# Attention on one core: rows of maxima transposed six steps ahead of their group instead of four, maxima computed 14 steps ahead instead of 12, one transpose of x a step later

## The chip, the cores and the metric

The kernel runs on one core of a Trainium2 chip. The metric is the device time in microseconds (us) of one execution; smaller is better. An engine works through its own list of instructions in order: TensorE (PE; its weight loads are shown as PEld), VectorE (DVE), ScalarE (ACT), GpSimd (POOL) and SyncE (SP), which here only issues DMAs. They wait for each other through semaphores.

## The reference, cut to what matters

Two transformer blocks run one after the other on x of 4 batches x 512 tokens x 288 channels, with 16 heads of 18 channels. The attention of one block is

```python
qkv = (h @ w_qkv + b_qkv).reshape(B, N, 3, nh, hd).transpose(2, 0, 3, 1, 4)
q, k, v = (qkv[0], qkv[1], qkv[2])
attn = jax.nn.softmax(jnp.einsum('bhqd,bhkd->bhqk', q, k) * hd ** (-0.5), axis=-1)
o = jnp.einsum('bhqk,bhkd->bhqd', attn, v).transpose(0, 2, 1, 3).reshape(B, N, C)
o = o @ w_proj + b_proj
x = x + g_msa[:, None, :] * o
```

Block 0 also normalises q and k by head, and has a plain MLP behind its attention; block 1 has four MLP experts, all of them computed and weighted by a top-2 gate. Only the attention of the two blocks is touched by the change.

## The kernel before, in words

The program is: a setup, attention of block 0, its MLP, attention of block 1, its MLP. Attention is one schedule of numbered steps n, written out by hand. A batch is 32 steps, step 32b+8g+u belonging to batch b, group g of four heads (0 to 3) and u from 0 to 7 (four tiles of 128 queries, two pairs of heads each). So step 0 is the first step of batch 0, and the last is 127; "a group" below is 8 steps, and a place in it is n modulo 8.

At step n PE issues, in this order: two exp scores of step n (line 540, into `ps_e`, three banks), which ACT turns into probabilities (L693); two max scores of step n + MAX_LEAD (L551, into `ps_m`), over which DVE takes the row maxima in one reduce (L870); every second step the four products with V (L568, into `ps_o`); and then what tables of offsets put on that step. A max score waits until the reduce of the step before has read `ps_m`, so maxima go round a loop PE, DVE, PE.

The tables, each with an offset that holds for every batch (add 32b):

- `ROWS_AT[g]`: PE transposes the 8 x 2 columns of maxima of group g (L577); ACT copies them to `neg_rows` one step later (L758); SP writes them two steps later with two DMAs as a row of the stack `STK` (L1090). The first exp score of group g, at 8g, waits for that row.
- `QKV_AT`: the qkv product of a later batch, 14 matmuls in two halves of 7 (L619). For batches 2 and 3 the halves fall on steps 4 to 30 and 36 to 62, always on places 4 and 6 of a group. No qkv product stands on a step past 62.
- `QK_AT`: transposes of q and k (L527), at places 7 and 1; ACT copies them (L751, L748), POOL splits them (L955, L1023), and SP issues six DMAs for each side into `STK` (L1082), three steps behind the transposes. The first max score of group g waits for these loads.
- `OUT_AT`: transposes of a group's output (L527 on `OT`), at place 3; DVE divides them by the sums one step later, behind the reduce of that step (L904, L906, `normalise_out`).
- `XT_AT`: transposes of the normalised x (L527 on `xn`), which DVE modulates a step later (L879); `OT_AT`, `PROJ_AT`: transposes and projection of the attention output.

All of these tables' PSUM tiles share two banks, `ps_x`, which are handed out in turn by the order of the uses in time (`SharedBanks`): each use takes the bank of the use before the last, and PE waits until the engine that reads that one has freed it:

```python
        plan = [(("mx", g), ROWS_AT[g]) for g in range(NG)]
        plan += [(("out", g), OUT_AT[g]) for g in range(NG)]
...
        n = self.order[use]
        return n % 2, n // 2 + 1
...
                k, turn = BANKS.at(*use)
                if turn > 1:
                    pe.wait_ge(free[k], turn - 1)
```

DVE's list of a step begins with the reduce of maxima, then come `normalise_out`, `gated`, `modulate` and the head variances. SP's list of a step begins with the row of maxima and goes on with the stack loads.

Of the kernel before, what the change touches and what calls it, by code (L numbers as in the profile page):

```python
# [21 lines left out]
NG = NH // HG  # L22
# [45 lines left out]
class AttentionWeights:  # L68


    def __init__(self, ctx, sem, sb, L, S):
        l = L["l"]
        self.l = l
        self.loads = []
        self.tiles = []
        for name, cols, bias, dst in (("w_qkv", 3 * C, "b_qkv", S["Wqkv"]),
                                      ("w_proj", C, "b_proj", S["Wproj"]),
                                      ("w_gate", 4, None, S["Wgate"])):
            if name in L:
                raw = sb(ctx, f"raw_{name}{l}", [P, 2, cols], F32)  # L80
                rest = sb(ctx, f"raw_{name}_rest{l}", [P, cols], F32)
                rows = BIAS_ROWS if bias else 3 * CR
                self.tiles.append((dst, raw, rest, rows, cols))
                self.loads.append((raw[:, :, :], L[name][0:2 * P, :].rearrange("(k p) n -> p k n", p=P)))
                for r in range(3):
                    self.loads.append((rest[CR * r:CR * r + CR, :], L[name][2 * P:C, :]))
                if bias:
                    self.loads.append((rest[3 * CR:BIAS_ROWS, :], L[bias].partition_broadcast(2)))
        if l == 0:
            self.mean = sb(ctx, f"head_mean{l}", [P, 3, 2 * NH], F32)  # L90
            self.centred = sem(f"centred{l}")
        self.weights_in = sem(f"weights_in{l}")
        self.hi_step = sem(f"hi_step{l}")
        self.lo_step = sem(f"lo_step{l}")
# [247 lines left out]


SPLITS = 3
MAX_LEAD = 12
NORM_AT = -75
XT_AT = [-70, -70, -67]
QKV_AT = [-60 + 8 * i + 2 * h for i in range(TB) for h in range(2)]
QK_AT = [[8 * g - 25 + 2 * s for s in range(2)] for g in range(NG)]
ROWS_AT = [8 * g - 4 for g in range(NG)]  # L350
VALUES_AT = [[8 * g + 3 + 2 * i for i in range(TB)] for g in range(NG)]
OUT_AT = [8 * g + 11 for g in range(NG)]
OT_AT = [40, 40, 42]
# [5 lines left out]
def due(n, offset):  # L359


    b, rest = divmod(n - offset, TILES_A_BATCH)
    return b if rest == 0 and 0 <= b < B else None


class SharedBanks:


    def __init__(self):
        plan = [(("mx", g), ROWS_AT[g]) for g in range(NG)]  # L370
        plan += [(("out", g), OUT_AT[g]) for g in range(NG)]
        plan += [(("ot", c), OT_AT[c]) for c in range(3)]
        plan += [(("proj", i), PROJ_AT[i]) for i in range(TB)]
        plan += [(("xt", c), XT_AT[c]) for c in range(3)]
        plan += [(("qkv", i, h), QKV_AT[2 * i + h]) for i in range(TB) for h in range(2)]
# [18 lines left out]
def attention(nc, sem, sb, pb, L, S):  # L394
# [10 lines left out]
    with ctx:  # L405
# [91 lines left out]
        def step_of(n):  # L497


            b, u = divmod(n, TILES_A_BATCH)  # L500
            return (b, *divmod(u, STEPS)) if 0 <= b < B else None
# [10 lines left out]
        def _(pe):  # L512
# [30 lines left out]
            def max_scores(n, b, g, u):  # L543
                i, pr = divmod(u, 2)
                if u == 0:
                    pe.wait_ge(loaded[g], LOADS * (b + 1))
                if n >= 1:
                    pe.wait_ge(max_done, n)
                for jl in range(2):
                    rows = slice(64 * jl, 64 * jl + M_ROW)  # L550
                    mm = pe.matmul(ps_m[:, jl, :], STK[g][rows, 0, pr, P * i:P * i + P],  # L551
                                   STK[g][rows, 1, pr, :], start=True, stop=True)
                    mm.then_inc(max_full, 1)
# [80 lines left out]
            for n in range(FIRST_STEP, LAST_STEP + 1):  # L634
                now, ahead = step_of(n), step_of(n + MAX_LEAD)
                if now:
                    exp_scores(n, *now)
                if ahead:
                    max_scores(n + MAX_LEAD, *ahead)
                for g in range(NG):  # L640
# [4 lines left out]
                for g in range(NG):  # L645
                    b = due(n, ROWS_AT[g])
                    if b is not None:
# [13 lines left out]
                for c in range(3):  # L661
                    b = due(n, XT_AT[c])
                    if b is not None:
# [14 lines left out]
        def _(act):  # L678
# [99 lines left out]
            for n in range(FIRST_STEP, LAST_STEP + 1):  # L778
                for g in range(NG):
                    b = due(n, ROWS_AT[g] + 1)  # L780
                    if b is not None:
# [35 lines left out]
        def _(dve):  # L817
# [44 lines left out]
            def maxima(n, b, g, u):  # L862
                i, pr = divmod(u, 2)
                group = b * NG + g
                if u == 0 and group >= 2:
                    bb, gg = before(*before(b, g))
                    k, turn = BANKS.at("mx", gg, bb)
                    dve.wait_ge(full[k], turn)
                dve.wait_ge(max_full, 2 * n + 2)
                dve.reduce_max(neg_max[:, group % 2, :, pr, i:i + 1], ps_m[:, :, :], AX, negate=True  # L870
                               ).then_inc(max_done, 1)
# [54 lines left out]
            for n in range(FIRST_STEP, LAST_STEP + 1):  # L926
                ahead = step_of(n + MAX_LEAD)
                if ahead:
                    maxima(n + MAX_LEAD, *ahead)
                for g in range(NG):  # L930
# [7 lines left out]
                for c in range(3):  # L938
                    b = due(n, XT_AT[c] + 1)
                    if b is not None:  # L940
# [12 lines left out]
        def _(pool):  # L953
# [86 lines left out]
            for n in range(FIRST_STEP, LAST_STEP + 1):  # L1040
# [16 lines left out]
                for c in range(3):  # L1057
                    b = due(n, XT_AT[2] + 2 + c)
                    if b is not None:
# [17 lines left out]
        def _(sp):  # L1077
# [20 lines left out]
            for n in range(FIRST_STEP, LAST_STEP + 1):  # L1098
                for g in range(NG):
                    b = due(n, ROWS_AT[g] + 2)  # L1100
                    if b is not None:
# [646 lines left out]
```

## Time and profile before

| | |
|---|---|
| time, median of 3 runs | 1577.99 us (1575.3 to 1578.88) |
| time of the profiled execution | 1571.89 us |
| its span, first to last instruction | 1569.9 us |
| PE busy | 1294.1 us, 82% of the span |
| DVE busy | 835.0 us, 53% |
| ACT busy | 594.6 us, 38% |
| POOL busy | 404.9 us, 26% |
| mean granted clock of PE | 0.887 of full speed |

PE is the busiest engine, but its busy time is made of stages with different limits. The granted clock has two levels here, 0.5 (1.2 GHz) and 1.0 (2.4 GHz); a mean between them says how a stretch was split.

### The profile page before, as it was taken

How to read it: one execution, taken by the hardware profiler on the slowest of the kernel's cores; microseconds unless marked ns; L12 is line 12 of the kernel's file. 1: busy time of each engine (PE TensorE's matmuls, PEld its weight loads, DVE VectorE, ACT ScalarE, POOL GpSimd, SP SyncE). 2: the span in 40 equal slices, each digit the busy share in tenths (PEclk: the TensorE clock that was granted, in tenths of full speed). 3: DMA queues.
4: the chain of work that ended last, by engine and by line, in shares of the span. 5: the costliest groups of instructions: out<-in, count | busy, mean ns of one | idle time of the engine just before them, and what ended most of it. 6: DMA issues, size and time to landing. Idle time of an engine off the chain costs nothing. (4 is left out here: it accounts for less than half of the span.)

```text
span 1569.9 us, 19484 instructions
## 1 busy us (share of the span) xinstructions
PE 1294.1 (82%) x7033; PEld 896.7 (57%) x7033; DVE 835.0 (53%) x1377; ACT 594.6 (38%) x1117; POOL 404.9 (26%) x385
## 2 busy tenths in 40 slices
PE   6458889898938994668888998499895995999998
PEld 1434334433326994544444333388795985888997
DVE  2426465566438655045555665265757557445445
ACT  2223466556633321215555666343321221122221
POOL 1454244342136003223241431320425005000000
PEclk9666899989968997858999999789987998999999
DMA  6011101111022000011111110220012001000000
GB/s 206 16 38 53 46 29 53 43 51 57 1 73 63 1 1 16 10 59 47 46 46 46 48 61 9 72 65 1 28 49 76 0 0 46 1 0 0 15 15 30
DMA packets 36556, 59.47 MB, mean 38 GB/s; under 512 B 5791, under 2 KB 19604, under 8 KB 36482
## 3 DMA queue, kind: packets, MB, share of 16 engines
q1 hardware_dynamic: 36482, 58.50, 11.3%
q8 instruction: 44, 0.72, 0.2%
q14 instruction: 30, 0.25, 0.1%
HBM read 27.49 MB, written 2.41 MB: 19 GB/s over the span
## 5 line engine op out<-in xcount | busy, mean ns | idle before, releaser
L870 DVE TENSOR_REDUCE neg_max_a<-ps_m 128x2 f32<-128x1024 f32 x256 | 313.8, 1226 | 277.4 <-PE ps_m L551 277.2
L1614 PE MATMUL ps_y<-W_m,HHI_m 128*128 128x288 f32 x1440 | 299.3, 301 | 40.0 <-DVE HLO_m L1504 39.7
L1598 PE MATMUL ps_h<-XS_m,W_m 128*128 (+3 forms) x1260 | 321.3, 400 | 4.9 <-DVE W_m L1432 4.9
L693 ACT ACTIVATE probs_a<-ps_e 128x512 f32<-128x512 f32 x512 | 272.4, 596 | 124.0 <-PE ps_e L540 123.2
L1364 ACT ACTIVATE G_m<-ps_h,b1T 128x512 f32<-128x512 f32 x180 | 123.4, 689 | 463.4 <-PE ps_h L1598 461.5
L1614 PEld LDWEIGHTS ps_y<-W_m,HHI_m 128*128 128x128 f32 x1440 | 242.0, 193 | 59.3 <-DVE HLO_m L1504 47.3
L1598 PEld LDWEIGHTS ps_h<-XS_m,W_m 128*128 128x128 f32 (+1 forms) x1260 | 233.8, 192 | 48.4 <-issue 5.3
L1614 PE MATMUL ps_y<-W_m,HLO_m 128*128 128x288 f32 x720 | 215.1, 299 | 0.0
L1502 DVE CAST HHI_m<-G_m 128x512 fp32r<-128x512 f32 x180 | 87.1, 484 | 227.9 <-ACT G_m L1364 227.7
L619 PE MATMUL ps_x<-Wqkv,XS_a 128*128 128x432 f32 (+1 forms) x448 | 132.4, 454 | 51.2 <-DVE ON_a L906 26.7
L551 PE MATMUL ps_m<-STK 54*128 54x512 f32 x512 | 126.8, 492 | 54.5 <-DVE neg_max_a L870 35.2
L540 PE MATMUL ps_e<-STK 55*128 55x512 f32 x512 | 157.2, 516 | 16.4 <-ACT probs_a L693 11.9
L1504 DVE TENSOR_TENSOR HLO_m<-G_m,HHI_m 128x512 fp32r<-128x512 f32 x180 | 143.5, 797 | 6.2
L619 PEld LDWEIGHTS ps_x<-Wqkv,XS_a 128*128 128x128 f32 (+1 forms) x448 | 103.6, 242 | 70.5 <-DVE ON_a L906 24.7
L568 PE MATMUL ps_o<-probs_a,V_a 128*19 128x512 f32 x1024 | 143.4, 634 | 0.0
L1614 PEld LDWEIGHTS ps_y<-W_m,HLO_m 128*128 128x128 f32 x720 | 138.5, 192 | 0.0
L540 PEld LDWEIGHTS ps_e<-STK 55*128 55x128 f32 x512 | 61.7, 194 | 119.7 <-ACT probs_a L693 68.0
L551 PEld LDWEIGHTS ps_m<-STK 54*128 54x128 f32 x512 | 53.8, 207 | 94.1 <-DVE neg_max_a L870 63.7
L955 POOL TENSOR_SCALAR src_a<-qkt_a 72x512 fp32r<-72x512 f32 x64 | 39.5, 617 | 200.7 <-ACT qkt_a L751 163.2
L1023 POOL TENSOR_TENSOR src_a<-qkt_a,src_a 72x512 fp32r<-72x512 f32 x64 | 81.5, 1274 | 5.3
L734 ACT ACTIVATE QK_a<-ps_x 128x432 f32<-128x432 f32 x32 | 17.0, 531 | 127.1 <-PE ps_x L619 127.1
L1310 POOL TENSOR_TENSOR XS_m<-xt_m,XS_m 128x512 fp32r<-128x512 f32 x16 | 24.1, 1509 | 153.7 <-ACT XS_m L1343 153.7
(173 smaller groups left out, 1151.1 us busy)
## 6 DMA issues: line engine op xcount, KB each, us to landing
STK<-src_a SPq DMA_DIRECT2D x384, 72.0 KB
raw_m<-in_L_cond_w SPq DMA_DIRECT2D x18, 576.0 KB, 4.0
X<-in_x SPq DMA_DIRECT2D x1, 2304.0 KB, 14.4
gates<-mod_rows SPq DMA_DIRECT2D x4, 576.0 KB, 4.0
out<-X SPq DMA_DIRECT2D x4, 576.0 KB, 3.0
raw_m<-in_L_cond_w SPq DMA_DIRECT2D x14, 144.0 KB, 2.6
wm_s<-in_L_cond_w_mod SPq DMA_DIRECT2D x1, 1728.0 KB
wm_s<-in_L_cond_w_adaln SPq DMA_DIRECT2D x1, 1728.0 KB
```

Of the source, the lines that this page charges most:

```text
L540: pe.matmul(ps_e[:, e % E_RING, :], STK[g][rows, 1, pr, P * i:P * i + P], STK[g][rows, 0, pr, :], start=True, stop=True).then_inc(exp_full, 1)
L551: mm = pe.matmul(ps_m[:, jl, :], STK[g][rows, 0, pr, P * i:P * i + P], STK[g][rows, 1, pr, :], start=True, stop=True)
L568: mm = pe.matmul(ps_o[32 * j:32 * j + HD + 1, :], V[:, b % 3, i, HG * g + j, :], probs[:, (TB * (b * NG + g) + i) % 3, pr, jl, :], start=( ...
L619: mm = pe.matmul(ps[:, 0:HALF], XS[0:r, x, P * i:P * i + P], Wqkv[0:r, w, HALF * h:HALF * h + HALF], start=(n == 0), stop=(n == len(PAIRS) ...
L693: act.activation(probs[:, tile % 3, pr, jl, :], ps_e[:, e % E_RING, :], ACT.Exp, scale=SCALE).then_inc(exp_done, 1)
L870: dve.reduce_max(neg_max[:, group % 2, :, pr, i:i + 1], ps_m[:, :, :], AX, negate=True).then_inc(max_done, 1)
L1023: pool.tensor_tensor(src[:, lo, :], qkt[:, side, :], f(src[:, hi, :]), ALU.subtract).then_inc(src_done, 1)
L1364: act.activation(G[:, c % 3, :], ps_h[:, c % 3, :], ACT.Gelu_apprx_tanh, bias=S["b1T"][l][:, NHC * e + c:NHC * e + c + 1]).then_inc(gelu_d ...
L1502: dve.tensor_copy(HHI[:, c % 3, :], G[:, c % 3, :]).then_inc(h_hi, 1)
L1504: dve.tensor_tensor(HLO[:, c % 3, :], G[:, c % 3, :], f(HHI[:, c % 3, :]), ALU.subtract).then_inc(h_lo, 1)
L1598: mm = pe.matmul(ps_h[:, c % 3, :], W1[e % n_slots][0:r, w, P * c:P * c + P], XS[0:r, x, bass.ds(b * NB, NB)], start=(m == 0), stop=(m == ...
L1614: mm = pe.matmul(ps_y[:, k, 0:C], h[:, c % 3, cols], w2[:, w, c, :], start=(c == 0 and m == 0), stop=(c == NHC - 1 and m == 2))
```

## The change

Three tables get other numbers. The maxima run 14 steps ahead of their exps instead of 12. The rows of maxima are transposed at 8g-6 instead of 8g-4, copied at 8g-5 and written at 8g-4. The second of the three transposes of x moves from -70 to -69. No instruction is added or removed; the order of the uses of the two `ps_x` banks follows from the tables.

```diff
 SPLITS = 3
-MAX_LEAD = 12
+MAX_LEAD = 14
 NORM_AT = -75
-XT_AT = [-70, -70, -67]
+XT_AT = [-70, -69, -67]
 QKV_AT = [-60 + 8 * i + 2 * h for i in range(TB) for h in range(2)]
 QK_AT = [[8 * g - 25 + 2 * s for s in range(2)] for g in range(NG)]
-ROWS_AT = [8 * g - 4 for g in range(NG)]
+ROWS_AT = [8 * g - 6 for g in range(NG)]
 VALUES_AT = [[8 * g + 3 + 2 * i for i in range(TB)] for g in range(NG)]
 OUT_AT = [8 * g + 11 for g in range(NG)]
```

The first place is PE's list in the attention of block 0, from the end of step 18 (place 2) through step 20 (place 4) to step 21, before. `ps_m` are max scores, `ps_e` exp scores, `ps_o` products with V; `ps_x` is the pair of shared banks.

```order
L551 MATMUL ps_m<-STK_0 128x512 x2
L540 MATMUL ps_e<-STK_0 128x512 x2
L551 MATMUL ps_m<-STK_0 128x512 x2
L568 MATMUL ps_o<-probs_a,V_a 19x512 x4
L527 MATMUL ps_x<-ident,OT_a 128x128 x4
L540 MATMUL ps_e<-STK_0 128x512 x2
L551 MATMUL ps_m<-STK_0 128x512 x2
L577 MATMUL ps_x<-ident,neg_max_a 16x128
L619 MATMUL ps_x<-Wqkv,XS_a 128x432 x7
L540 MATMUL ps_e<-STK_0 128x512 x2
```

The same stretch of PE's list, now:

```order
L551 MATMUL ps_m<-STK_0 128x512 x2
L577 MATMUL ps_x<-ident,neg_max_a 16x128
L540 MATMUL ps_e<-STK_0 128x512 x2
L551 MATMUL ps_m<-STK_0 128x512 x2
L568 MATMUL ps_o<-probs_a,V_a 19x512 x4
L527 MATMUL ps_x<-ident,OT_a 128x128 x4
L540 MATMUL ps_e<-STK_0 128x512 x2
L551 MATMUL ps_m<-STK_0 128x512 x2
L619 MATMUL ps_x<-Wqkv,XS_a 128x432 x7
L540 MATMUL ps_e<-STK_0 128x512 x2
```

The transpose of the maxima has moved from between the output transposes and the qkv product to ahead of both. By the rule of the two banks the qkv product took the bank of the output transposes before, and takes that of the maxima now.

The second place is SP's list in the same attention, its beginning and its end, as a difference.

```order
-L1082 DMA STK_0<-src_a 18x2x512 x36
+L1082 DMA STK_0<-src_a 18x2x512 x30
 L1090 DMA STK_0<-neg_rows_a 1x8x128 x2
 L1082 DMA STK_0<-src_a 18x2x512 x12
```

Each pair of row DMAs now stands ahead of the second side's six loads of that step, where it stood behind them.

The third place is PE's list ahead of the first exp score, from the first max score on.

```order
-L551 MATMUL ps_m<-STK_0 128x512 x2
+L551 MATMUL ps_m<-STK_0 128x512 x6
 L619 MATMUL ps_x<-Wqkv,XS_a 128x432 x7
 L551 MATMUL ps_m<-STK_0 128x512 x4
```

Two more steps of max scores stand ahead of the first qkv product there; at the other end the last two steps of max scores are missing, so two more steps consist of exp scores alone.

## Rows read from the trace of the kernel before

**Rows 1.** Stretches of the span: length, busy us by engine (instructions), clock, DMA.
```profile
107.90:137.80 29.90, 23.99 (x79) 14.49 (x79) 16.77 (x16) 5.85 (x13) 12.19 (x14) 0.58 0.16 60
137.80:306.20 168.40, 145.89 (x762) 69.67 (x761) 96.88 (x109) 95.20 (x198) 66.24 (x68) 0.87 0.12 43
...
865.50:961.20 95.70, 85.80 (x511) 35.81 (x509) 63.78 (x65) 61.98 (x124) 36.11 (x36) 1.00 0.13 48
961.20:986.10 24.90, 22.74 (x139) 9.37 (x135) 7.88 (x12) 17.87 (x35) 0.00 (x0) 1.00 0.01 1
```

**Rows 2.** Who waited for the tile ON: engine, tile, line, us, times.
```profile
  PE ps_x L619: 26.7, 14
```

**Rows 3.** PE in time, block 1, steps 12 and 13.
```profile
731.79 0.50 PE L540 MATMUL ps_e<-STK 55*128 55x512 f32 x2
...
732.46 0.28 PE L577 MATMUL ps_x<-ident,neg_max_a 128*16 128x128 f32 x1
734.60 1.65 PE L619 MATMUL ps_x<-Wqkv,XS_a 128*128 128x432 f32 x7 [1.87 <-DVE ON_a L906]
736.18 0.50 PE L540 MATMUL ps_e<-STK 55*128 55x512 f32 x2
...
737.84 0.50 PE L540 MATMUL ps_e<-STK 55*128 55x512 f32 x2
```

**Rows 4.** DVE in time, the same stretch.
```profile
732.67 1.23 DVE L870 TENSOR_REDUCE neg_max_a<-ps_m 128x2 f32<-128x1024 f32 x1 [1.09 <-PE ps_m L551]
...
734.09 0.46 DVE L906 TENSOR_TENSOR ON_a<-ps_x,rden_a 128x288 f32<-128x288 f32 x1
736.99 1.23 DVE L870 TENSOR_REDUCE neg_max_a<-ps_m 128x2 f32<-128x1024 f32 x1 [2.44 <-PE ps_m L551]
```

**Rows 5.** PE in time, block 1, steps 20 and 21.
```profile
750.65 0.50 PE L540 MATMUL ps_e<-STK 55*128 55x512 f32 x2
...
753.46 2.16 PE L619 MATMUL ps_x<-Wqkv,XS_a 128*128 128x432 f32 x7 [1.86 <-DVE ON_a L906]
755.55 0.79 PE L540 MATMUL ps_e<-STK 55*128 55x512 f32 x2
...
758.19 0.50 PE L540 MATMUL ps_e<-STK 55*128 55x512 f32 x2
```

**Rows 6.** PE in time, block 1, steps 67 to 70, without a qkv product.
```profile
870.90 0.50 PE L540 MATMUL ps_e<-STK 55*128 55x512 f32 x1 [0.32 <-ACT probs_a L693]
...
873.70 0.49 PE L540 MATMUL ps_e<-STK 55*128 55x512 f32 x2
...
875.85 0.50 PE L551 MATMUL ps_m<-STK 54*128 54x512 f32 x2 [0.42 <-DVE neg_max_a L870]
...
877.26 0.50 PE L540 MATMUL ps_e<-STK 55*128 55x512 f32 x2
```

**Rows 7.** PE in time: exp scores that waited for a row of maxima.
```profile
158.64 0.50 PE L540 MATMUL ps_e<-STK 55*128 55x512 f32 x2 [1.30 <-DMA STK<-neg_rows_a]
...
881.90 0.50 PE L540 MATMUL ps_e<-STK 55*128 55x512 f32 x2 [0.31 <-DMA STK<-neg_rows_a]
```

**Rows 8.** Stretches: steps 8 to 15 of block 0, then of block 1.
```profile
158.64:182.55 23.91, 21.18 (x92) 9.05 (x92) 11.09 (x11) 10.92 (x22) 4.47 (x5) 0.71 0.10 37
723.65:742.50 18.85, 15.74 (x94) 7.24 (x93) 10.43 (x10) 11.05 (x23) 3.78 (x4) 1.00 0.14 49
```

**Rows 9.** PE in time, block 0: max scores ahead of the first exp.
```profile
111.42 0.79 PE L551 MATMUL ps_m<-STK 54*128 54x512 f32 x2
113.57 0.80 PE L551 MATMUL ps_m<-STK 54*128 54x512 f32 x2 [1.35 <-DVE neg_max_a L870]
```

**Rows 10.** SP's DMA issues in time, blocks 0 and 1.
```profile
156.11 1.36 SPq L1090 DMA_DIRECT2D STK<-neg_rows_a  x2
...
932.81 10.80 SPq L1082 DMA_DIRECT2D STK<-src_a  x12
```

**Rows 11.** PE in time, block 1: the first max score behind those last loads.
```profile
954.31 0.39 PE L551 MATMUL ps_m<-STK 54*128 54x512 f32 x2
```

## The prediction, made before the changed kernel ran

> **What bounds the kernel now.** I read the stretches first [rows 1], to split attention into its stages: the 12 steps of maxima ahead of the first exp (29.90 us in block 0), steps 0 to 63 with a qkv product on places 4 and 6 (168.40 us in block 0), the following 48 steps without one (64 to 111, 95.70 us in block 1, clock 1.00), and the last 16 steps, of which 12 hold no maxima (24.90 us). The MLPs and the setup contain nothing that is moved. PE is busy for 145.89 of 168.40 us in the second stage, but at a clock of 0.87, and DVE and ACT for under 60% of it. So PE's list bounds this stage, by its work and by the waits inside it.
>
> Then I looked for the waits that end last on PE there. The qkv product waits for DVE's `ON` 14 times, 26.7 us in all [rows 2]: 7 groups in each block, steps 12, 20, ..., 60. The timeline shows the mechanism. At step 12 the transpose of maxima (732.46) goes through at once, and the qkv product behind it sits idle for 1.87 us [rows 3]. It needs the `ps_x` bank that the output transposes filled a step earlier, and DVE frees it only behind the reduce of the same step: 1.23 us of reduce from 732.67, reciprocal, `ON` of 0.46 us from 734.09 [rows 4]. So PE stands in its own list behind a max score whose reduce has just begun.
>
> A step pair without this product, steps 68 and 69, takes 873.70 to 877.26, 3.56 us, with PE waiting for the reduce of maxima (0.42) [rows 6]. This is the second limit, the loop of maxima, and the floor for every pair.
>
> **The change, part by part.** *The bank order.* With rows at place 2 the uses in time are k transposes (1), maxima (2), output (3), qkv (4), qkv (6), q transposes (7). The qkv product at place 4 now takes the bank of the maxima, which ACT reads at place 3, a whole step ahead of it. The output's bank goes to the second qkv product at place 6, two steps behind DVE's read. I went through the whole order of both kernels for uses whose bank is freed only in the same step. Of the 14 such waits on `ON`, 12 vanish. The two that stay are at step 28 of each block: transposes of x stand at 26 and 27, so the parity is another one there, and qkv still gets the output's bank.
>
> Term 1: 12 waits of 1.87 us [rows 3] are 22.4 us.
>
> Term 2: the transpose of maxima itself, 0.28 us [rows 3], leaves the pair at place 4 and goes in ahead of the exp scores at place 3, where PE idles 0.32 us for ACT anyway [rows 6]. 12 x 0.28 = 3.4 us; without that cover, nothing. I take 3.
>
> Term 3: the clock. Steps 12 and 13 of block 1 last from 731.79 to 737.84, 6.05 us, with qkv at 1.65 us [rows 3]. Steps 20 and 21 have the same list and the same wait, but take 750.65 to 758.19, 7.54 us: after the idle 1.86 us seven qkv matmuls take 2.16, exp scores 0.79 instead of 0.50 [rows 5]. So such a pair runs partly at 1.2 GHz, and this costs 1.49 us. Of the 12 pairs, three have the qkv product at 1.65 us like the one and nine at more like the other; 9 x 1.49 = 13.4 us. Where no such wait stands, block 1 keeps a clock of 1.00 for 95.70 us [rows 1]. Bounds: 0 if the clock falls as before, and 12 x 1.49 = 17.9 if more of the stage speeds up with it. I take 10, three quarters of 13.4, since other short waits stay. The Trainium skill (TensorE: Matmul & The Clock Gate, section "A second HAM failure mode: psum-queue depth-cycling") says that short idles of PE between groups of matmuls, as PSUM banks are cycled, make the clock swing between its levels. By that rule nearly all of term 3 would come back, and the trace agrees in that the slow stretches sit on these waits.
>
> A pair then lasts 6.05 - 1.87 - 0.28 = 3.9 us, above the floor of 3.56 [rows 6], so the loop of maxima takes nothing back. DVE has room too: reduce, reciprocal and `ON` are done about 2 us behind the max score [rows 4], before the next max score is issued behind a qkv product of 1.65.
>
> *The rows' lead.* Four steps are now left between the row's DMA and its exp, where two were. Before, step 8 of block 0 waited 1.30 us for its row and another step 0.31 [rows 7], since SP came to the row only at 156.11, behind the second side's stack loads [rows 10]. The first came with a slow stretch: steps 8 to 15 took 23.91 us at clock 0.71 in block 0, 18.85 us at 1.00 in block 1 [rows 8]. Term 4: the waits are 1.6 us; of the other 5.06 - 1.3 = 3.8 us, 1.5 belong to term 3, so up to 2.3 remain. I take 3 in all, bounds 1 and 4.
>
> *Maxima 14 ahead.* Two steps of maxima alone are added ahead of the first exp. No other work stands on those steps, and the loads that release the first max score come no earlier. In this stage a step of maxima without anything beside it takes 113.57 - 111.42 = 2.15 us [rows 9], so the first exp comes 4.3 us later. Behind, two steps that held both scores now hold exps alone. A step with both takes 95.70/48 = 2.0 us; the last 16 steps are 4 with both and 12 with exps alone, so one of these takes (24.90 - 4 x 2.0)/12 = 1.4 [rows 1]. That gives back 1.2 us. Term 5: 4.3 - 1.2 = 3.1 us a block, +6.2; bounds +5.6 (a max step costs the same wherever it stands, so only two exp steps of 1.4 a block are added at the end) and +8.6 (nothing given back).
>
> *SP and the loads.* Row DMAs, two of 0.68 us, go ahead of the second side's six loads, and a group's first max score comes two steps earlier. In block 1 the last loads were issued by 943.61 and their max score came at 954.31, 10.7 us later [rows 10, 11]; that is the narrowest but for the first groups of each block, which the first steps of maxima cover. Less two steps of 2.0 us and 1.4 us of row DMAs, 5 us remain, of which landing takes part. Cost 0. The row's copy is ready before SP reaches it: ACT does it at the top of place 3.
>
> *One transpose of x later.* At step 27 the output transposes no longer wait for the modulated x, the moved transpose does instead, behind 0.6 us of other work. 0, give or take 1 us.
>
> **Sum.** -22.4 - 3 - 10 - 3 + 6.2 = -32.2 us. The profiled execution, 1571.9 us, becomes 1539.7. That execution was 6.1 us below the median of the runs shown, so for the median I take 1578.0 - 32.2 = 1546 us.
>
> **The rivals.**
> A: only the waits go, the clock keeps falling as often as before (terms 2 and 3 are 0, term 4 is 1, term 5 is 8.6): -22.4 - 1 + 8.6 = -14.8, 1563 us. For it: other waits of PE stay, and the stage ahead of the first exp is at 0.58 anyway [rows 1]. Against it: the 1.00 of the stage without such waits.
> B, slower: the stack loads become late. The point from which it decides is the roughly 3 us that are left once landing is taken from the 5 us. If SP stands at the row for a copy that ACT makes two steps later than I think (4 to 5 us), each of 28 groups would start its maxima about 2 us late: +56 - 32.2 = +24, 1602 us. Against it: ACT's copy is at the top of its step, ahead of the exps.
> C: the freed time turns into waits for maxima, as if the floor of a pair in this stage were not 3.56 but near 6 us, because DVE's `normalise_out` now delays the reduce of the next step. Then only terms 4 and 5 count: -3 + 6.2 = +3.2, 1581 us. Against it: the next reduce started 2.44 us after DVE went idle [rows 4].
>
> **How the numbers follow.** My forecast has a chance of 0.78, A 0.11, B 0.05, C 0.06. The forecast's own bounds are -22.4 - 3.4 - 17.9 - 4 + 5.6 = -42, 1536 us, and, with term 2 at 0, term 3 at 4 and term 4 at 1, -22.4 - 4 - 1 + 6.2 = -21, 1557. A lies at 1563. The range over 8 in 10 is 1534 to 1564, which takes in A and some 2 us for the spread of the runs (1575 to 1579 before) at the low end. 0.2%, 3 us, is about what a measurement of this kernel can tell from no change. Faster holds my forecast, A and a little of the others: 0.89; same 0.04; slower 0.07.
>
> **What would show each step.** Term 1: the waits of the qkv product for `ON` fall from 14 to 2, at step 28 of each block. Terms 1 to 3: the groups with qkv shrink from about 20 us to about 17, and the clock of steps 0 to 63 rises from 0.87 to above 0.93. Term 4: no exp score waits for a row. Term 5: the stretch from the first max score to the first exp grows by about 4 us, that from the last max score to the end of the exps by about 2.7. B would show as max scores waiting for stack loads, C as longer waits of max scores for the reduce at places 5 and 6. A clock that falls in the groups as before would make it A.

## The result, and the profile after

| | before | changed |
|---|---|---|
| first measurement, median | 1576.64 us (1575.25 to 1578.88, 4 runs) | 1529.06 us (1524.96 to 1536.87, 4 runs) |
| profiled execution | 1571.89 us | 1536.87 us |

The ratio is 0.9703 [0.9661, 0.9744]: 3.0% faster, some 47 us. I had forecast 1546 us (1534 to 1564). The direction was right, the size was too small by a third, and the time lies below the range. The profiled execution, on the other hand, came to 1536.9 where the sum had said 1539.7. That looks like a hit, but is none: more was gained in the attention stages than forecast, a longer setup and a longer end of the program hid it in this execution, and executions of the changed kernel differ by more than 10 us.

The stages first; these rows answer to [rows 1]: length, busy us (instructions) of PE, PEld, DVE, ACT and POOL, granted clock, DMA share, GB/s. Of block 0, the stretch before the first exp, steps 0 to 63 and 64 to 111; then the same of block 1.

```profile
113.00:146.10 33.10, 26.02 (x81) 15.21 (x81) 19.88 (x21) 5.84 (x13) 12.15 (x14) 0.55 0.15 54
146.10:289.70 143.60, 135.21 (x762) 64.33 (x761) 97.19 (x109) 94.44 (x198) 66.17 (x68) 0.94 0.14 51
289.70:391.00 101.30, 91.18 (x512) 37.77 (x511) 67.19 (x70) 63.16 (x126) 38.33 (x38) 0.93 0.13 45
655.30:689.70 34.40, 27.42 (x81) 16.23 (x81) 18.47 (x17) 5.75 (x13) 8.54 (x11) 0.52 0.14 52
689.70:830.30 140.60, 132.01 (x763) 63.05 (x761) 86.91 (x85) 91.86 (x190) 46.92 (x51) 0.96 0.14 52
830.30:925.00 94.70, 85.63 (x510) 35.88 (x509) 63.82 (x65) 61.90 (x124) 36.05 (x36) 1.00 0.13 48
```

Steps 0 to 63 fell from 168.4 to 143.6 us in block 0 and from 161.3 to 140.6 in block 1, and their clock rose from 0.87 and 0.90 to 0.94 and 0.96. The stretch before the first exp grew by 3.2 and 3.6 us. Steps 64 to 111 moved by 1 us in either block.

The wait of the qkv product for DVE's `ON`, who waited and how often; it answers to [rows 2]:

```profile
  PE ps_x L619: 4.0, 2
```

The 14 waits have become 2, of 2.0 us each. PE in time, block 1, from the end of step 10 to step 14, against [rows 3]:

```profile
713.61 0.40 PE L551 MATMUL ps_m<-STK 54*128 54x512 f32 x2
713.94 0.28 PE L577 MATMUL ps_x<-ident,neg_max_a 128*16 128x128 f32 x1
...
716.86 0.66 PE L527 MATMUL ps_x<-ident,OT_a 128*128 128x128 f32 x4
717.44 0.50 PE L540 MATMUL ps_e<-STK 55*128 55x512 f32 x2
717.78 0.40 PE L551 MATMUL ps_m<-STK 54*128 54x512 f32 x2
718.11 1.65 PE L619 MATMUL ps_x<-Wqkv,XS_a 128*128 128x432 f32 x7
...
721.35 0.51 PE L540 MATMUL ps_e<-STK 55*128 55x512 f32 x2
```

The qkv product follows its max score without a gap, and the pair takes 717.44 to 721.35, 3.91 us. DVE meanwhile, against [rows 4]:

```profile
718.25 1.23 DVE L870 TENSOR_REDUCE neg_max_a<-ps_m 128x2 f32<-128x1024 f32 x1 [1.02 <-PE ps_m L551]
719.39 0.25 DVE L904 RECIPROCAL rden_a<-ps_x 128x16 f32<-128x16 f32 x1
719.67 0.46 DVE L906 TENSOR_TENSOR ON_a<-ps_x,rden_a 128x288 f32<-128x288 f32 x1
720.50 1.23 DVE L870 TENSOR_REDUCE neg_max_a<-ps_m 128x2 f32<-128x1024 f32 x1 [0.37 <-PE ps_m L551]
```

The same three operations now run beside the qkv product; DVE still waits 0.37 us for the next max score, so it is not late. At step 28, where the wait stays, PE in time, block 1:

```profile
750.42 0.66 PE L527 MATMUL ps_x<-ident,OT_a 128*128 128x128 f32 x4
751.66 0.63 PE L527 MATMUL ps_x<-ident,xn_a 128*128 128x128 f32 x4 [0.58 <-DVE xt_a L879]
...
754.96 1.65 PE L619 MATMUL ps_x<-Wqkv,XS_a 128*128 128x432 f32 x7 [2.01 <-DVE ON_a L906]
```

The moved transpose of x waits 0.58 us behind the output's, and the product 2.01 us.

The rows of maxima: no exp score waits for one any more. Before, four did, 3.4 us in all on PE: the two of [rows 7], and the first exp score of step 104 of either block:

```profile
392.20 0.53 PE L540 MATMUL ps_e<-STK 55*128 55x512 f32 x2 [0.88 <-DMA STK<-neg_rows_a]
...
946.18 0.50 PE L540 MATMUL ps_e<-STK 55*128 55x512 f32 x2 [0.88 <-DMA STK<-neg_rows_a]
```

Steps 8 to 15 of block 0 and then of block 1, against [rows 8]:

```profile
166.02:182.79 16.77, 15.85 (x92) 7.24 (x91) 11.09 (x11) 11.12 (x23) 4.92 (x5) 1.00 0.16 58
709.21:726.01 16.80, 15.80 (x92) 7.24 (x91) 10.43 (x10) 11.03 (x23) 3.77 (x4) 1.00 0.15 55
```

Block 0's slow group has gone: 23.9 us became 16.8, at full clock. SP in time, in block 0, against [rows 10]:

```profile
154.15 4.86 SPq L1082 DMA_DIRECT2D STK<-src_a  x6
159.04 1.35 SPq L1090 DMA_DIRECT2D STK<-neg_rows_a  x2
160.85 9.50 SPq L1082 DMA_DIRECT2D STK<-src_a  x7
```

The row of group 1 is issued at 159.04, seven us ahead of its exp at 166.02, behind six loads instead of twelve.

### The profile page after: what moved, and what is told of

The parts are those of the page before. It is cut to its first block and busy times, and to the rows that moved or that the text cites. A ratio compares the mean times of both kernels' runs of the same rounds, so it can differ in the third digit from the quotient of the medians.

```text
span 1534.9 us, 19484 instructions
## 1 busy us (share of the span) xinstructions
PE 1283.9 (84%) x7033; PEld 890.2 (58%) x7033; DVE 833.5 (54%) x1377; ACT 593.0 (39%) x1117; POOL 404.6 (26%) x385
## 5 line engine op out<-in xcount | busy, mean ns | idle before, releaser
L540 PE MATMUL ps_e<-STK 55*128 55x512 f32 x512 | 153.4, 502 | 12.0 <-ACT probs_a L693 11.0
L619 PE MATMUL ps_x<-Wqkv,XS_a 128*128 128x432 f32 (+1 forms) x448 | 125.6, 436 | 29.1 <-POOL XS_a L977 22.5
L568 PE MATMUL ps_o<-probs_a,V_a 128*19 128x512 f32 x1024 | 139.2, 617 | 0.0
L619 PEld LDWEIGHTS ps_x<-Wqkv,XS_a 128*128 128x128 f32 (+1 forms) x448 | 99.4, 232 | 51.4 <-POOL XS_a L977 24.1
```

The lines of the kernel that those rows point to most:

```text
L540: pe.matmul(ps_e[:, e % E_RING, :], STK[g][rows, 1, pr, P * i:P * i + P], STK[g][rows, 0, pr, :], start=True, stop=True).then_inc(exp_full, 1)
L568: mm = pe.matmul(ps_o[32 * j:32 * j + HD + 1, :], V[:, b % 3, i, HG * g + j, :], probs[:, (TB * (b * NG + g) + i) % 3, pr, jl, :], start=( ...
L619: mm = pe.matmul(ps[:, 0:HALF], XS[0:r, x, P * i:P * i + P], Wqkv[0:r, w, HALF * h:HALF * h + HALF], start=(n == 0), stop=(n == len(PAIRS) ...
```

## The experiments

Ratios are to the kernel before, which ran beside each. The stages are those of each kernel's profile. Two theories were to be told apart: *bank order* (the waits of the qkv product for `ON`, and the slow clock behind them, make the gain, and the lead only costs) and *lead and rows* (the greater distances make it).

**The two kernels again.** No edit.

> The kernel before, once more, for a second profiled execution of it. The first took 1571.9 us, 5 us under its median. If that one was simply a favourable execution (setup until the first max score 107.9 us there, 113.0 us in the changed kernel's), this one takes 1574 to 1579 us, with the surplus in the setup or the MLPs, and the attention stages as in the first: steps 0 to 63 at 168 and 161 us. If the slow stretches of the clock in attention differ from execution to execution, these two stages differ by more than 3 us from the first profile. Ratio 1.000.

> The changed kernel, once more. Its first profiled execution took 1536.9 us and its runs since then 1525 to 1530. If the bank order explains the whole difference (12 step pairs from 7.4 us to 3.9), steps 0 to 63 take at most 144 and 141 us again, and the rest of the gap to 1525 is in block 0's slow groups (steps 24 to 31 at 23.0 us, 64 to 71 at 22.0), which then come out shorter. If it is in setup and MLPs, those change. Ratio about 0.970.

> The changed kernel, a third profiled execution. The stretch from first max score to first exp was 33.1 and 34.4 us at clock 0.55 and 0.52 in its first profile, 30.7 and 30.7 at 0.69 in its second. If the lead's cost hangs on the clock of that stretch, this one is again near 33 to 34 us at a clock under 0.62 or near 31 at about 0.69. If the cost is the added work, it does not follow the clock.

Before: 1.0028 [1.0004, 1.0053], profiled at 1578.8 us. The same kernel thus came out 0.3% off itself, so a difference of that size in the ratios below says little. Its steps 0 to 63 took 168.5 and 161.4 us, as in the first profile to within 0.1; the surplus of 7 us lies in the setup until the first max score (113.0 us instead of 107.9), the stretch behind it (0.7 us) and the end of the program (0.9 us). So the first profile of before had been a favourable execution, almost wholly outside the stages that the change touches.

Changed: 0.9703 [0.9663, 0.9742], and 0.9694 [0.9641, 0.9747]. Its profiles took 1524.7 and 1534.1 us. Where executions differ is seen in the stages; first the second profile, the stretch before the first exp and steps 0 to 63, block 0, then block 1:

```profile
111.40:142.10 30.70, 22.78 (x83) 13.48 (x83) 19.93 (x21) 5.80 (x13) 12.19 (x14) 0.69 0.16 58
142.10:284.10 142.00, 132.60 (x762) 62.60 (x761) 97.17 (x109) 94.42 (x198) 66.17 (x68) 0.96 0.14 51
...
647.20:677.90 30.70, 22.77 (x81) 13.47 (x81) 18.63 (x17) 5.71 (x13) 8.69 (x11) 0.69 0.16 58
677.90:818.00 140.10, 131.15 (x764) 62.52 (x763) 86.77 (x85) 91.88 (x190) 46.74 (x51) 0.98 0.14 52
```

The third profile, the stretch before the first exp of either block:

```profile
110.00:143.10 33.10, 26.06 (x81) 15.21 (x81) 19.86 (x21) 5.84 (x13) 12.13 (x14) 0.55 0.15 54
...
652.30:686.80 34.50, 27.47 (x83) 16.24 (x83) 18.53 (x17) 5.75 (x13) 8.60 (x11) 0.52 0.14 52
```

14 steps of maxima take 30.7 us at a clock of 0.69 and 33.1 to 34.5 at 0.52 to 0.55; 12 steps took 29.9 to 30.8 at 0.57 and 0.58 in the kernel before. So the price of the lead goes with the clock that this stretch is granted, from nothing to 3.6 us a block. The other runs with 14 steps fall into the same two groups: 30.5 to 31.3 us at 0.69 or 0.70, and 33.1 to 34.3 at 0.55 to 0.62. What decides the clock there is not shown: it is the same program, and in `e_rows_late` block 0 took 33.1 us at 0.55 and block 1 30.6 at 0.69 within one execution. No run sets this clock by itself, so that it makes the price is argued from these pairs of numbers.

**The lead alone** (`e_lead14`), on the kernel before:

```diff
-MAX_LEAD = 12
+MAX_LEAD = 14
```

> The kernel before with maxima 14 steps ahead and nothing else. Theory bank order: the 14 waits of the qkv product for ON stay, and only the cost of the lead shows: first max score to first exp 3 to 4 us longer in each block, the end 1 us shorter, together +4 to +6 us, ratio 1.003. Theory lead: the distance of the maxima itself helps PE, the ratio falls below 0.99.

1.0037 [1.0018, 1.0056]. That is 5.8 us slower, but the unchanged kernel measured with it lay at 1.0028, so the time alone doesn't tell a cost from none. The waits for `ON`, who and how often:

```profile
  PE ps_x L619: 25.7, 14
```

They stay, and the stretch before the first exp takes 34.3 and 33.6 us, at clock 0.57 and 0.62, 3 to 4 us more than before. This is as the bank order theory expected: the distance of the maxima by itself brings nothing. It is there for the rows: with 12 steps of lead the last maxima of a group are made at 8g-5, so a transpose of the row at 8g-6 would come before them; with 14 they are made at 8g-7.

**The waits put back** (`e_wait`), on the changed kernel, in the qkv product behind its `fill`:

```diff
                 ps, filled = fill("qkv", i, h, b)
+                out_n = TILES_A_BATCH * b + QKV_AT[2 * i] - 1
+                for g in range(NG):
+                    ob = due(out_n, OUT_AT[g])
+                    if h == 0 and ob is not None:
+                        k, turn = BANKS.at("out", g, ob)
+                        pe.wait_ge(free[k], turn)
```

> The changed kernel with one wait put back: the first half of each qkv product waits until the output's bank of the step before has been read, whichever bank it uses itself. Rows, lead and transposes as changed. Theory bank order: the 14 waits for ON are back, 1.9 us each, with the clock falling behind them; 12 pairs go from 3.9 to between 6 and 7.5 us, so +26 to +42 us against the changed kernel, ratio to the kernel before 0.99 to 1.00. Theory lead and rows: the gain stays, ratio 0.97 to 0.98.

0.9962 [0.9935, 0.9989], 1567.1 us against 1525.9 of the changed kernel measured with it: this wait alone is worth 41 us. It is back at all 14 places, 2.1 us at nearly all of them. PE in time, block 1, steps 12 and 13:

```profile
722.11 0.50 PE L540 MATMUL ps_e<-STK 55*128 55x512 f32 x2
722.45 0.40 PE L551 MATMUL ps_m<-STK 54*128 54x512 f32 x2
724.94 1.62 PE L625 MATMUL ps_x<-Wqkv,XS_a 128*128 128x432 f32 x7 [2.10 <-DVE ON_a L912]
...
728.15 0.51 PE L540 MATMUL ps_e<-STK 55*128 55x512 f32 x2
```

This pair takes 6.04 us, at full clock, as in the kernel before, although the transpose of maxima has left it: the wait has grown from 1.87 to 2.10 us in its place. Steps 20 and 21 took 7.5 again. Over the 12 pairs (steps 12, 20, 36, 44, 52, 60 of both blocks) the time is 88.6 us in both profiles of before, 87.3 here, and 46.8 in all three profiles of the changed kernel. The bank order theory stands. By the ratio some 6 us of the gain, 2 to 10 by its interval, are left with the waits back in; that they are what rows and lead bring net is likely, but not shown by this run.

**The row's DMA late** (`e_rows_late`), on the changed kernel:

```diff
-                    b = due(n, ROWS_AT[g] + 2)
+                    b = due(n, ROWS_AT[g] + 4)
```

> The changed kernel with SP writing the row of maxima at 8g-2 as before, behind the second side's loads; transposes, bank order and lead as changed. This takes the row's lead alone away. Putting back the waits for ON left 8 us of the gain (0.9962); if those come from the row's lead, the exp scores wait for rows again, steps 8 to 15 of block 0 go from 16.8 us back towards 20 or more, and the kernel takes 4 to 8 us more than the changed one, ratio 0.973 to 0.976. If they come from the clock alone, nothing moves: 0.970.

0.9779 [0.9734, 0.9824], about 12 us slower than the changed kernel, more than expected. Eight exp scores wait for their rows, 8.7 us on PE, where in the kernel before four did, 3.4 us. At step 8 of block 0:

```profile
166.90 0.50 PE L540 MATMUL ps_e<-STK 55*128 55x512 f32 x2 [0.86 <-DMA STK<-neg_rows_a]
```

The 12 pairs stay at 46.8 us; the loss shows around steps 8 and 40 of both blocks (steps 39 to 41 take 10.1 us in block 0, 6.3 in the changed kernel). Step 40 has no such wait in the kernel before and 2.4 us of it here. So the row's lead matters more once the pairs are short: PE then comes to the exp sooner, and the old distance of two steps is no longer enough. The two effects are not independent, and a sum of parts measured on the kernel before would miss this one. Steps 64 to 111 lose too: they take 104.2 and 95.8 us, against 98.9 to 101.3 and 94.6 or 94.7 with the row early, and the waits of 0.9 us at step 104 are back in both blocks. So the gain of the changed kernel in these steps is the rows' as well.

**The product moved instead** (`e_qkv5`), on the kernel before:

```diff
-QKV_AT = [-60 + 8 * i + 2 * h for i in range(TB) for h in range(2)]
+QKV_AT = [-60 + 8 * i + 1 + h for i in range(TB) for h in range(2)]
```

> The kernel before with the first half of the qkv product one step later, at place 5, lead 12 and rows at 8g-4 as before. DVE then reads the output a step ahead of it, so the wait for ON goes without any of the three edits of the change. Theory bank order: steps 0 to 63 fall by 15 to 22 us in each block, with no cost of lead, but the product now stands beside V products and next to its second half, so less than the full 42 us: ratio 0.970 to 0.980. Theory lead and rows: within 0.3% of before but for the waits, at most 26 us, ratio 0.985 or more.

0.9853 [0.9824, 0.9883]: 23 us faster than before, without any edit of the change. No product waits for `ON` here. It is less than the bank order theory expected (0.970 to 0.980), and the rival's forecast, 0.985 or more, fits the time too: steps 0 to 63 take 149.9 and 152.0 us, an ordinary group 17.8 us where the changed kernel has 16.8, and steps 24 to 31 of block 1 25.7 us, since the second half of the product now waits for DVE's last modulated x (8.3 us in 4 waits) and the matmuls around it ran slowly (the two halves took 2.87 and 2.44 us; block 0, with the same waits and halves of 1.62 and 1.64, takes 21.5). So the time of this run doesn't tell the theories apart. It does show that a good part of the gain is to be had without lead or rows, by taking the waits for `ON` away in another manner, at a place with waits of its own.

**Less lead** (`e_rows5`), on the changed kernel:

```diff
-MAX_LEAD = 14
+MAX_LEAD = 13
-ROWS_AT = [8 * g - 6 for g in range(NG)]
+ROWS_AT = [8 * g - 5 for g in range(NG)]
```

> The changed kernel with lead 13 and rows of maxima at 8g-5. The maxima's transpose still stands ahead of the output's in its step, so qkv at place 4 gets the maxima's bank, but ACT reads that only in the same step 4, behind its exps of step 3: waits of 0 to 1 us for ACT there. The lead costs half. Theory bank order: 12 pairs between 4 and 5 us, the prologue 2.1 us a block shorter, ratio to before 0.970 to 0.976.

0.9830 [0.9793, 0.9866], outside what was expected. The wait for `ON` stays away at 12 places, and the 12 pairs keep their 3.9 us, less than the 4 to 5 expected. But ACT now waits 39.7 us in 32 waits for the transpose of maxima, which at place 3 stands behind the products with V in PE's list, and seven exp scores wait for their rows, 7.1 us. The bank order has moved too: the row of maxima now follows the projection in its step, and the output transposes at steps 51 and 83 of either block get the projection's bank, which DVE frees only in the same step (2.6 us in 4 waits). PE in time, block 1, step 83:

```profile
893.22 0.63 PE L527 MATMUL ps_x<-ident,OT_a 128*128 128x128 f32 x4 [0.65 <-DVE xn_a L919]
```

So this run is no test of the lead alone. Its profile fell on an execution 16 us above its median, so its stages are not compared. That these waits make the 20 us that it loses to the changed kernel is likely, but none was shown by itself.

**The transposes of x** (`e_xt_orig` and `e_xt_fix`), on the changed kernel:

```diff
-XT_AT = [-70, -69, -67]
+XT_AT = [-70, -70, -67]
```

> The changed kernel with the second transpose of x back at -70. At step 28 the qkv product then no longer gets the output's bank, so that wait (2.0 us) goes, but at step 26 the second transpose of x gets the bank of the maxima transposed in the same step, which ACT reads only a step later, behind its exps: a wait of 1 to 2 us there, in steps -6 and 26. Net within 3 us of the changed kernel, either sign, ratio to before 0.968 to 0.973.

0.9683 [0.9656, 0.9710], 1521.1 us. Taking back this part of the change is no loss. The stages show a gain: against the first profile of the changed kernel the pair of steps 28 and 29 falls from 9.1 (block 0) and 6.6 (block 1) to 4.5 us, and steps 24 to 31 from 23.0 and 20.4 to 19.1 and 19.0, though step 26 is 1.1 us longer. In time the difference to the changed kernel is inside the intervals.

```diff
-XT_AT = [-70, -69, -67]
+XT_AT = [-70, -67, -65]
...
-                    b = due(n, XT_AT[2] + 2 + c)
+                    b = due(n, -65 + c)
```

> The changed kernel with the transposes of x at -70, -67 and -65 (POOL's splits of them stay on their steps). By the bank order no use is left that waits for DVE in its own step. The pair of steps 28 and 29 falls from 9.1 and 6.6 us to about 4.5: 2 to 4 us less in each block, ratio to before 0.966. If the clock in block 0 falls for another reason, only about 1 us each.

0.9599 [0.9573, 0.9625], 1511.0 us, and better than expected. PE in time, block 1, from step 27 into step 29:

```profile
730.39 0.66 PE L527 MATMUL ps_x<-ident,OT_a 128*128 128x128 f32 x4
730.97 0.50 PE L540 MATMUL ps_e<-STK 55*128 55x512 f32 x2
731.31 0.39 PE L551 MATMUL ps_m<-STK 54*128 54x512 f32 x2
731.63 1.65 PE L619 MATMUL ps_x<-Wqkv,XS_a 128*128 128x432 f32 x7
```

No use of the two banks is left whose bank DVE frees in the same step. Steps 24 to 31 take 17.6 us in both blocks, and the stages of steps 0 to 63, block 0 and block 1:

```profile
138.50:275.60 137.10, 130.94 (x762) 62.41 (x761) 97.02 (x110) 94.24 (x198) 65.70 (x68) 0.98 0.15 53
...
670.80:807.40 136.60, 130.69 (x762) 62.58 (x761) 86.78 (x86) 91.73 (x190) 46.35 (x51) 0.98 0.15 53
```

This version beats both kernels.

**The sum into X later** (`e_add_late`), on `e_xt_fix`:

```diff
-                b = due(n, PROJ_AT[TB - 1] + 2)
-                if b is not None:
-                    add_output(b)
+                for late in (2, 5):
+                    b = due(n, PROJ_AT[TB - 1] + late)
+                    if b is not None and (b == 0) == (late == 5):
+                        add_output(b)
```

> The kernel with the transposes of x at -70, -67 and -65, and in addition POOL's sum into X of batch 0 three steps later. In every profile so far a small DVE operation (line 890) takes 2.15 us at step 65 of block 0, against 0.2 elsewhere, while POOL's sum of 2.62 us runs, and steps 64 to 71 take 22 us instead of 16. If the sum holds DVE up, block 0's steps 64 to 111 fall from 102.4 to about 97 us and the ratio from 0.960 to 0.957. If not, no change.

0.9609 [0.9569, 0.9648]: no difference to `e_xt_fix` that could be told, where 0.957 was expected. The stage itself gained, more than expected. DVE in time in `e_xt_fix`, then POOL:

```profile
280.58 2.15 DVE L890 TENSOR_SCALAR h_ve_a<-h_var_a 128x64 f32<-128x64 f32 x1
```

```profile
280.05 2.62 POOL L1031 TENSOR_TENSOR X<-X,xn_a 128x1152 f32<-128x1152 f32 x1 [1.52 <-DVE xn_a L919]
```

Here line 890 across the kernel, with the sum moved (duration in ns, least, median, most):

```profile
L890 DVE TENSOR_SCALAR h_ve_a<-h_var_a x8: 195/196/1149, 70.3 to 280.5; 128x64 f32<-128x64 f32 x8
```

The 2.15 us are gone (the longest, 1.15 us, is one in the setup, as in every run), and block 0's steps 64 to 111 fell from 102.4 to 94.8 us, with the clock at 1.00 instead of 0.92. But the last 16 steps of block 0 took 3.0 us more in this profile, with exp scores at 0.80 us for some steps, and the stretch before the first exp of block 1 2.3 more, at a clock of 0.56 instead of 0.69. So 5.3 of the 7.6 us were lost elsewhere, and the ratio shows no gain. Whether the moved sum brings these slow stretches on, or they differ from execution to execution, is not shown.

## Why the prediction was wrong in size

The mechanism was right in its main part: bank order, the 12 of 14 waits, where the two others stay, pairs of 3.9 us, DVE not late, loads in time. The measured time lies below the range because the slow clock (term 3) and the rows (term 4) were priced too low and the lead (term 5) too high, all three in one direction.

*Terms 1 and 2.* 12 pairs lasted 88.6 us and last 46.8, so terms 1 to 3 together are -41.8, where the sum had -35.4. Idle time and transpose of maxima are one thing and not two: in `e_wait` the pair without the transpose took the same 6.04 us, with a wait of 2.10 us. At full clock, 6.05 us each, 12 pairs would take 72.6 us, 25.8 more than they take now; the sum had 22.4 + 3. That leaves 16.0 us for the slow clock and the longer waits.

*Term 3, the clock, is the step that failed by most.* "I take 10, three quarters of 13.4" against 16.0. The working had 13.4 from nine pairs at 1.49 and left out that the pairs at step 36 took 9.07 and 8.68 us. The quarter was taken off because other short waits stay. They do, 0.37 us for the reduce ahead of step 12 for one, but they cost the pairs no clock: every one of the 12 went to 3.9 us, in all three profiles. The Trainium skill (TensorE: Matmul & The Clock Gate, section "A second HAM failure mode: psum-queue depth-cycling") says that short idles of PE between groups of matmuls, as PSUM banks are cycled, make its clock swing between the two levels. These runs agree: nine of the 12 pairs were slow with the waits, none without them, and nine again where `e_wait` put them back.

*Term 4, the rows, was 3 and is 7.5.* It counted two waits, 1.6 us, where the trace of before has four, 3.4 us: the two at step 104 were overlooked. With the pairs left out, steps 0 to 63 of both blocks fell by another 4.5 us on average of the profiles (329.88 to 283.52 us, less 41.84 for the pairs), of which 3.4 in steps 8 to 15 of block 0. Steps 64 to 111, for which I forecast nothing, gave 3.0, and they are lost again in `e_rows_late`. The term was also priced for the kernel before alone. With the pairs short, the row's lead is worth 12 us and not 7.5, because without it the shortened groups run into the rows: I asked what the wait costs now and not what is late next when everything ahead of it gets faster.

*Term 5, the lead, was +6.2.* On average of three profiles the stretch before the first exp is 2.2 us longer a block than before, and the end 0.3 shorter: +3.8. The first profile, with this stretch at the lower clock in both blocks, has +6.1, so the estimate was good for such an execution. It missed that the same stretch can run at 0.69 and then costs nothing. The end gave back 0.3 us a block and not 1.2.

*The sum.* By these stages, -41.8 - 4.5 - 3.0 + 3.8 = -45.5 us, which fits the ratio of 0.970 (-47) to within 2 us. Against -32.2, 6.4 us come from the pairs, 4.5 from the rows and 2.4 from the lead.

*The first profile's near hit* (1536.9 against 1539.7) was luck. Steps 0 to 111 gave 9.4 us more than forecast in it; its setup was 5.1 us longer than in the first profile of before and the end of the program 1.6 longer, which hid most of that, while the lead cost what the sum said. The 6.1 us added for the median were nearly right: the second profile of before lies 1 us from its median, and the median measured beside the changed kernel was 1576.6 us, 1.4 under the one taken.

*The rivals.* A (clock not returned) is refuted by the pairs at 3.9 us, B (late loads) by the absence of any wait of a max score for loads but the first of each block, 9.6 us and 9.9 before, and C by DVE's own wait of 0.37 us. All three lie above the measured time; the forecast had no case below its own, and the low end of the range got 2 us for that. An upper bound of term 3 at 17.9 stood in the text, with 1536 us as the lowest of the forecast; the rows at step 104 left out, the lead's cost taken as certain and the 1.4 us of the median did the rest.

## What to carry to other kernels

Where few buffers are handed out in turn, a use inherits the wait of the use before the last: write down, for every use, which engine frees its buffer and in which step, and move a neighbour by one place to change the parity. Then go through the whole order again: `e_rows5` moved the rows by one step and put another use behind a bank that DVE frees late. A short idle that recurs costs more than its length if the clock falls behind it; price it by comparing the same list of instructions at either clock, and take the whole difference. And price a greater lead against the faster kernel, not the present one: a DMA whose wait is small today is late once the work ahead of it shrinks.

## What the runs showed of the hardware

The same program's stretch ahead of the first exp was granted a clock of 0.69 in one profile and 0.52 to 0.55 in two others, and took 30.7 or 33.1 to 34.5 us; steps 0 to 63 differed by under 2 us. The two profiles furthest apart lie 12 us from each other without any difference in the kernel's list, and half of that is in these two stretches.

A DVE operation on 64 elements a partition (L890) took 2.15 to 2.17 us at step 67 of block 0 in all 12 profiles in which POOL's sum of 2.62 us was running, and 0.20 us in `e_add_late`, where it was not. Beside POOL's subtraction of two tiles in SBUF (L977) it took 0.28 to 1.15 us in the kernel before and in `e_xt_fix`, ending 0.05 or 0.06 us behind it. DVE's reduce of `ps_m`, which reads PSUM, kept its 1.21 to 1.23 us beside the same sum of 2.62. The Trainium skill (SBUF — State Buffer, section "Terms") says that DVE and GpSimd share a pair of ports that one of them holds for a whole instruction, the other being blocked; the trace agrees, as DVE's operation started 0.53 us into the sum and ended 0.06 us behind it (282.73 and 282.67).
